# Rounding the first layer's feed-forward weights: a stage ahead of the token tiles, or between the first five slots

### What is the reference?

```python
def fp4_quant_dequant(x):                      # blocks of 16 along the last dim
    xb = x.reshape(shape[:-1] + (shape[-1] // BLOCK, BLOCK))
    scale = jnp.maximum(jnp.max(jnp.abs(xb), axis=-1, keepdims=True) / 6.0, 1e-12)
    xn = xb / scale
    idx = jnp.searchsorted(_MID, jnp.abs(xn))  # _GRID = 0, .5, 1, 1.5, 2, 3, 4, 6
    return (_GRID[idx] * jnp.sign(xn) * scale).reshape(shape)

def fp4_linear(x, w):
    return jnp.einsum('bsk,nk->bsn', fp4_quant_dequant(x), fp4_quant_dequant(w))

# _L0_ffn_ref: w_gate, w_up are (704, 256), w_down is (256, 704)
h = jax.nn.silu(fp4_linear(x, w_gate)) * fp4_linear(x, w_up)
return fp4_linear(h, w_down)

# reference
h = _L0_tok_ref(x, ...)
h = h + _L0_attn_ref(_layernorm(h), ...)
h = h + _L0_ffn_ref(_layernorm(h), w_gate, w_up, w_down)
h = h + _L1_attn_ref(_layernorm(h), ...)
h = h + _L1_ffn_ref(h, ...)
```

### What was edited?

The weight block is taken out. The convolution weights and the first input tile are loaded first, then gate, the small constants, the attention weights, up and down. Gate and up lie in 128 partitions by 1536 (the last group half filled), down in 128 by 1408. The steps of each weight's rounding are divided: scales on DVE, scaling on POOL, magnitude on ACT, two rounding operations on DVE, values on POOL; each step stands ahead of a slot or inside it, in slots 0 to 4. PE transposes gate and up ahead of slot 2 and down ahead of slot 4, into PSUM banks of the slots, and the high part (ACT) and the low part (DVE) are read from there. The four loads for the second layer move from the block to slot 5.

```diff
--- before
+++ after
-            graw, uraw = (tmp.enter_context(nc.sbuf_tensor(n, [WROWS, F0 // WROWS, DM], fp32)) for n in ("graw", "uraw"))
-            draw = tmp.enter_context(nc.sbuf_tensor("draw", [128, KC, F0], fp32))
-            gate_sb, up_sb = (tmp.enter_context(nc.sbuf_tensor(n, [128, KC, F0], fp32)) for n in ("gate_sb", "up_sb"))
...
-                    sp.dma_start(graw[:], gate_w.rearrange("(j p) k -> p j k", p=WROWS)).then_inc(wgate_loaded, 16)
-                    sp.dma_start(uraw[:], up_w.rearrange("(j p) k -> p j k", p=WROWS)).then_inc(wup_loaded, 16)
-                    sp.dma_start(draw[:], down_w.rearrange("(c p) k -> p c k", p=128)).then_inc(wdown_loaded, 16)
...
-                    sp.wait_ge(wload, 16 * n)
-
-                    for dst, src in (("wq_sb", wq), ("wk_sb", wk), ("wv_sb", wv), ("wo_sb", wo)):
-                        sp.dma_start(w1[dst][:], src.rearrange("(c p) n -> p c n", p=128)).then_inc(w1_loaded, 16)
...
-                    dve.wait_ge(wload, 16 * 12)
...
-                    fp4_quantize(dve, st, graw[:].rearrange("p j k -> p (j k)"), small, binade, WROWS, F0 // WROWS * DM)
-                    st.wait()
-                    dve.wait_ge(wup_loaded, 16)
-                    fp4_quantize(dve, st, uraw[:].rearrange("p j k -> p (j k)"), small, binade, WROWS, F0 // WROWS * DM)
-                    st.wait()
-                    dve.wait_ge(wdown_loaded, 16)
-                    fp4_quantize(dve, st, draw[:].rearrange("p c k -> p (c k)"), small, binade, 128, KC * F0)
-                    st.end()
-                    for n, ((hi, lo), full) in enumerate(((gate_w0, gate_sb), (up_w0, up_sb))):
-                        dve.wait_ge(whigh, n + 1)
-                        dve.tensor_tensor(lo[:], full[:], hi[:].bitcast(fp32), ALU.subtract).then_inc(wlow, 1)
...
-                    for n, (src, _, rows, cols) in enumerate(JOBS):
-                        pe.wait_ge(wquant, FP4_OPS * (1 + (n >= NG) + (n >= 2 * NG)))
-                        if n >= 2:
-                            pe.wait_ge(wcopied, n - 1)
-                        pe.transpose(WBANK[n % 2][0:cols, 0:rows], src, ident[0:rows, 0:rows]).then_inc(wtrans, 1)
-
-                @block.scalar
-                def _(act):
-                    for n, (_, dst, rows, cols) in enumerate(JOBS):
-                        act.wait_ge(wtrans, n + 1)
-                        act.activation(dst, WBANK[n % 2][0:cols, 0:rows], ACT.Copy).then_inc(wcopied, 1)
-                        if n == NG - 1 or n == 2 * NG - 1:
-                            act.wait_ge(wcopied, n + 1)
-                            (hi, _), full = ((gate_w0, gate_sb), (up_w0, up_sb))[n // NG]
-                            act.activation(hi[:], full[:], ACT.Copy).then_inc(whigh, 1)
...
+        wraw = {"gate": sb("graw", [128, GROUPS, DM]), "up": sb("uraw", [128, GROUPS, DM]), "down": sb("draw", [128, KC, F0])}
+        wflat = {n: t[:].rearrange("p j k -> p (j k)") for n, t in wraw.items()}
+        width = {"gate": GROUPS * DM, "up": GROUPS * DM, "down": KC * F0}
+        wsmall_t = {n: sb(f"{n}_small", [128, 3, width[n] // BLOCK]) for n in wraw}
+        wmag = {n: sb(f"{n}_mag", [128, width[n]]) for n in wraw}
+        LAST = F0 - 128 * (GROUPS - 1)
...
+        def slots(eng, slot, weights):
 
             for t in range(first):
+                weights(t)
                 slot(t, t % 2)
...
+                def weights(t):
+                    if t == 0:
+                        sp.dma_start(conv_sb[:], conv_w.rearrange("(c p) n -> p c n", p=128)).then_inc(wconv, 16)
+                        load(0, 0)
+                        for n, src in (("gate", gate_w), ("up", up_w)):
+                            rows = 128 * (GROUPS - 1)
+                            sp.dma_start(wraw[n][:, 0:GROUPS - 1, :], src[0:rows, :].rearrange("(j p) k -> p j k", p=128))\
+                                .then_inc(W[n]["loaded"], 16)
+                            sp.dma_start(wraw[n][0:LAST, GROUPS - 1, :], src[rows:F0, :]).then_inc(W[n]["loaded"], 16)
+                            if n == "gate":
+                                for dst, v in ((convb_bc, conv_b), (tokg_bc, tok_g), (tokb_bc, tok_b)):
+                                    sp.dma_start(dst[:], row_bc(v, 128)).then_inc(wsmall, 16)
+                                for dst, v in ((qb_col, q_b), (kb_col, k_b), (vb_col, v_b)):
+                                    sp.dma_start(dst[:], v).then_inc(wsmall, 16)
+                                for dst, v in ((q_sb, qkv_w[0]), (k_sb, qkv_w[1]), (v_sb, qkv_w[2])):
+                                    sp.dma_start(dst[:], v.rearrange("(c p) n -> p c n", p=128)).then_inc(wqkv, 16)
+                                sp.dma_start(outw_sb[:], out_w.rearrange("(c p) n -> p c n", p=128)).then_inc(wout, 16)
+                                sp.dma_start(outb_bc[:], row_bc(out_b, 128)).then_inc(wout, 16)
+                        sp.dma_start(wraw["down"][:], down_w.rearrange("(c p) k -> p c k", p=128)).then_inc(W["down"]["loaded"], 16)
+                    if t == 5:
+                        for dst, v in (("wq_sb", wq), ("wk_sb", wk), ("wv_sb", wv), ("wo_sb", wo)):
+                            sp.dma_start(w1[dst][:], v.rearrange("(c p) n -> p c n", p=128)).then_inc(w1_loaded, 16)
+
+                slots(sp, slot, weights)
...
                 def scores(t):
+                    if isinstance(t, int) and t == 1:
+                        pe.wait_ge(wfold, 6 + 2 * KC)
+                    if isinstance(t, int) and t == 2:
+                        pe.wait_ge(wlow, 4)
...
                 def qk_product(t):
+                    if isinstance(t, int) and t == 0:
+                        pe.wait_ge(wqkv, 16 * 3)
...
-                pe.wait_ge(wfold, 6 + 2 * KC)
-                pe.wait_ge(wcopied, len(JOBS))
-                pe.wait_ge(wlow, 2)
-                slots(pe, slot)
...
+                def weight_rows(n, c, bank):
+
+                    o = bank[:].rearrange("p a b -> p (a b)")
+                    for j in range(GROUPS):
+                        rows = 128 if j < GROUPS - 1 else LAST
+                        last = pe.transpose(o[:, 128 * j:128 * j + rows], wraw[n][0:rows, j, 128 * c:128 * (c + 1)],
+                                            ident[0:rows, 0:rows])
+                    last.then_inc(wtrans, 1)
+
+                def weights(t):
+                    if t == 0:
+                        pe.wait_ge(vones, 8)
+                        pe.wait_ge(wfold, 4)
+                    if t == 1:
+                        pe.wait_ge(wfold, 4 + KC)
+                        pe.wait_ge(wout, 32)
+                        for c in range(KC):
+                            last = pe.matmul(sc[:, 0, 0:DM], vb_wide[:, c, :], outw_sb[:, c, :], start=c == 0,
+                                             stop=c == KC - 1)
+                        last.then_inc(vbias, 1)
+                    if t == 2:
+                        pe.wait_ge(W["gate"]["ready"], 1)
+                        pe.wait_ge(S["PT_copied"], 1)
+                        weight_rows("gate", 0, pt)
+                        pe.wait_ge(S["att_step"], ATT)
+                        weight_rows("gate", 1, sc)
+                        pe.wait_ge(W["up"]["ready"], 1)
+                        pe.wait_ge(wlow, 1)
+                        weight_rows("up", 0, pt)
+                        pe.wait_ge(wlow, 2)
+                        weight_rows("up", 1, sc)
+                    if t == 4:
+                        pe.wait_ge(W["down"]["ready"], 1)
+                        pe.wait_ge(S["PT_copied"], 3)
+                        for c in range(KC):
+                            if c == 1:
+                                pe.wait_ge(whigh, 4 + 2)
+                            o = pt[:].rearrange("p a b -> p (a b)")
+                            for f, (b, w) in enumerate(F0C):
+                                last = pe.transpose(o[0:w, 128 * f:128 * (f + 1)], wraw["down"][:, c, b:b + w], ident[:])
+                            last.then_inc(wtrans, 1)
+
+                slots(pe, slot, weights)
...
                     copy(ln1T[:], tp[:, 0:256], "ln1T_copied")
+                    if isinstance(t, int) and t == 0:
+                        weight_magnitude("gate")
...
+                def weight_magnitude(n):
+                    act.wait_ge(W[n]["scaled"], 1)
+                    act.activation(wmag[n][:], wflat[n], ACT.Abs, scale=SLOPE).then_inc(W[n]["abs"], 1)
+
+                def weights(t):
+                    if t == 0:
+                        act.wait_ge(wsmall, 16 * 6)
+                        act.wait_ge(wfold, 5 + 2 * KC)
+                    if t == 1:
+                        weight_magnitude("up")
+                    if t == 2:
+                        for n in range(2 * KC):
+                            act.wait_ge(wtrans, n + 1)
+                            bank = (pt, sc)[n % 2][:].rearrange("p a b -> p (a b)")
```

(132 more changed lines are left out.)

98 lines of the change are left out of this document (14 added, 84 removed).

### What does the profiler show before the change?

The page is one execution under the profiler, slowest core; times in us unless marked ns, Lnnn a source line. Parts: engine busy times, 40 slices in busy tenths (PEclk is TensorE's granted clock), DMA queues, the critical chain, the costliest instruction groups (busy, mean ns, idle before and its releaser), DMA issues.

```text
span 4706.5 us, 119209 instructions
## 1 busy us (share of the span) xinstructions
PE 4435.2 (94%) x43016; PEld 3961.1 (84%) x43016; DVE 3343.0 (71%) x6915; ACT 2644.1 (56%) x5596; POOL 1951.6 (41%) x2582
## 2 busy tenths in 40 slices
PE   3999999999999966999999999999999999999997
PEld 2888888888888856899889889889889888988986
DVE  4888888888888863566666666666666666666665
ACT  2666666666666643455555555555555555555553
POOL 1455555555555532334334334334334334334333
PEclk9999999999999988999999999999999999999998
DMA  2000000000000010000000000000000000000000
GB/s 83 20 23 23 23 20 23 23 23 23 23 22 22 24 43 8 8 8 15 8 9 12 12 8 12 11 9 12 12 8 11 12 8 8 15 8 8 15 5 11
DMA packets 64944, 79.28 MB, mean 17 GB/s; under 512 B 8758, under 2 KB 51126, under 8 KB 64438
## 3 DMA queue, kind: packets, MB, share of 16 engines
q1 hardware_dynamic: 64566, 74.07, 5.4%
HBM read 49.40 MB, written 24.64 MB: 16 GB/s over the span
## 4 chain that ended last, share of the span: by engine, by line
PE 49%; issue 5%; DVE 3%; POOL 3%; ACT 2%; POOLq 0%; DVEq 0%; DMA 0%; ACTq 0%; SPq 0%
PE bA L938 10%; PE bA L939 8%; PE bA L940 8%; PE bS L1223 4%; PE bO L1245 2%; POOL sqs_lo L1638 2%; PE bB L938 2%; PE bA L1307 2%; PE bB L1208 2%; PE bB L1209 2%; PE bB L940 2%; PE bB L939 2%; DVE tanh_y L1524 1%; PE bT L1261 1%; PE bA L1308 1%
## 5 line engine op out<-in xcount | busy, mean ns | idle before, releaser
L1638 POOL TENSOR_TENSOR sqs_lo<-sq,sqs_hi 128x768 fp32r<-128x768 f32 x256 | 473.3, 1849 | 837.4 <-ACT sqs_hi L1358 833.6
L1449 DVE TENSOR_TENSOR qk_lo<-bA,qk_hi 128x384 fp32r<-128x384 f32 x512 | 283.6, 554 | 555.3 <-ACT qk_hi L1358 551.9
L1377 ACT ACTIVATE phi<-bB 128x768 f32<-128x768 f32 x256 | 207.9, 812 | 580.6 <-PE bB L1209 580.6
L1596 POOL TENSOR_TENSOR yT_lo<-tanh_y,yT_hi 128x384 fp32r<-128x384 f32 x256 | 258.0, 1008 | 509.5 <-ACT yT_hi L1358 509.5
L1358 ACT ACTIVATE qk_hi<-bA 128x384 fp32r<-128x384 f32 x512 | 251.1, 490 | 211.0 <-PE bA L940 211.0
L1459 DVE TENSOR_TENSOR aT<-bS,mask 128x1024 f32<-128x1024 f32 x256 | 311.2, 1216 | 1.1 <-PE bS L1228 1.1
L1367 ACT ACTIVATE sq<-bA 128x384 f32<-128x384 f32 x512 | 250.4, 489 | 63.4 <-DVE qk_lo L1449 63.3
L518 PE MATMUL bank<-down_sb,hqT 128*128 128x256 f32 x1128 | 278.7, 389 | 1.0 <-ACT hqT L600 1.0
L616 ACT ACTIVATE kblk<-gu,kb_masked,rowmask 128x128 f32<-128x128 f32 x752 | 270.7, 463 | 6.3 <-PE gu L542 6.3
L1407 ACT ACTIVATE pre<-bA,fc1b,fc1s 128x384 f32<-128x384 f32 x256 | 170.4, 666 | 176.7 <-PE bA L1308 176.7
L1307 PE MATMUL bA<-hT_lo,fc_w 128*128 128x384 f32 x512 | 209.8, 410 | 48.1 <-ACT pre L1407 43.4
(11 more groups left out here) (245 smaller groups left out, 15194.9 us busy)
## 6 DMA issues: line engine op xcount, KB each, us to landing
xT<-in_x SPq DMA_DIRECT2D x94, 256.0 KB, 2.6
h_scratch<-h SPq DMA_DIRECT2D x188, 64.0 KB, 1.9
hx<-h_scratch SPq DMA_DIRECT2D x32, 256.0 KB, 2.7
out<-res SPq DMA_DIRECT2D x32, 256.0 KB, 2.1
hx<-h_scratch SPq DMA_DIRECT2D x64, 64.0 KB, 2.5
out<-res SPq DMA_DIRECT2D x64, 60.0 KB, 1.8
q<-in_fc_q SPq DMA_DIRECT2D x2, 1024.0 KB, 6.6
wq_sb<-in_wq SPq DMA_DIRECT2D x1, 1024.0 KB, 4.9
```

The lines of the kernel that those rows point to most:

```text
L1449: dve.tensor_tensor(dst, src, hi.bitcast(fp32), ALU.subtract).then_inc(S[done], 1)
L1596: pool.tensor_tensor(yT[1][:, f % RING, :], tanh_y[f % 2][:], yT[0][:, f % RING, :].bitcast(fp32), ALU.subtract).then_inc(S["y_lo"], 1)
L1638: pool.tensor_tensor(sqs[1][:], sq[:], sqs[0][:].bitcast(fp32), ALU.subtract).then_inc(S["sq_lo"], 1)
```

### How long did it take before?

| | us |
|---|---|
| median of three runs | 4707.26 |
| the profiled execution's own time | 4708.4 |
| its span in the trace | 4706.5 |
| PE busy | 4435.2 (94%) |
| DVE busy | 3343.0 (71%) |
| ACT busy | 2644.1 (56%) |
| POOL busy | 1951.6 (41%) |

### Did it help?

The edit hardly moved the run time (-0.48%).

Over six runs the changed kernel takes 4683.64 us (4682.70 to 4688.81) against 4706.93 us (4704.36 to 4711.05) for the kernel before on the same chips: 23.3 us less, a ratio of 0.9952 with a 95% interval of 0.9942 to 0.9963. The profiled execution took 4682.7 us, its span in the trace is 4680.9 us (before 4708.4 and 4706.5).

A forecast was written before the change was run, and what follows sets the result against it. It took the kernel to be bound, where the change acts, by a serial chain before slot 0, not PE's work; 61 us gained less 2, 11, 5 and 5 lost made 38 us, so 4669 us, between 4657 and 4686.

The forecast's parts named there:

- The first read: DVE's first convolution read, slot 0: near 18 us instead of 78.82, 61 us gained, with convolution weights and first tile loaded first.
- the up scales and the gate rounding mostly fit, about 2 us lost: Slots 0 and 1: DVE has gaps (78.82 to 92.65 holds few short operations), so this weight work costs about 2 us.
- Ahead of slot 2: PE's 24 transposes, copies and low parts alternating over two banks, then down scales and POOL's down scaling: about 11 us lost.
- ahead of slot 3: The down magnitude, two rounding operations and POOL's values stand ahead of this slot: about 5 us lost.
- ahead of slot 4: Twelve transposes and four copies stand ahead of this slot: about 5 us lost.
- The prices: POOL at about 2.4 ns a column: 3.7 us per gate or up pass, 3.4 per down pass; PE's transposes 0.33 us each.
- The sum: Whole kernel: 61 - 2 - 11 - 5 - 5 = 38 us gained, giving 4669 us.
- The slots are already near 16 us apart, so little hides: Insertions ahead of slots 2 to 4: with slots already near 16 us apart, little of their cost hides.
- The feared other side: Insertions stall every engine 15 us in each of slots 1 to 4, moved second-layer loads delay slots 5 and 6: 4710 us.

### Why was the prediction right in direction and 15 us too hopeful?

**The main cause of the outcome.** The kernel got faster because the first slot no longer waited for the weight stage: it read its convolution 63 us earlier, at 15.77 us for 78.82. It got faster by only 23.3 us because the weight work then stood in the engines' fixed lists between the first slots and gave 35.7 us back by the sixth slot's read: with the rounding's arithmetic left out 18.4 of these 35.7 us went, and with the transposes and splits left out too another 14.9.

Of the 27.3 us left at the sixth read (131.51 for 158.84), the order of loads alone brought 10.7 (148.12 when only the loads were reordered), all the new weight work kept ahead of the first slot brought another 10.6 (137.49), and lying between the slots the last 6.0. The 10.6 us hold several things that no run took apart: three engines instead of one, half the rounding operations, fuller transposes and copies, and a first tile loaded early. The times agree on the first part only: beside the kernel before they fell by 12.0 us with the loads alone, by 14.5 with the new weight work kept ahead of the first slot and by 23.3 with the change, each with an interval of about 5 us to either side. By them lying between the slots is worth 8.8 us and the new stage 2.5. Which of these two is the larger stays open.

**The first read.** Forecast near 18 us, 61 us earlier; measured 15.77, 63 us earlier. Right.

**The step that failed: "the up scales and the gate rounding mostly fit, about 2 us lost" in slots 0 and 1.** The second read alone lost 10.8 us, 7.5 of them on DVE. The idle time that I counted on was there, but DVE could not use it: its list had an addition first that waited for a PE product, behind PE's work of slot 0, and DVE sat idle for 8.56 us to 31.22; then 9.2 us of weight work stood ahead of the read. With the addition moved behind that work and nothing else changed, the second read came at 34.19 for 40.38, the sixth 6.2 us earlier, and the kernel took 4679.78 us. The same work also cost more than its own rows: a rounding operation took 4.24 us for 1.70 beside a POOL operation on the same memory. The Trainium skill says of this, in "SBUF — State Buffer", section "Who interferes with whom", that a DVE instruction with two inputs in SBUF contends with a GpSimd (POOL) instruction that reads SBUF, and in "SBUF: two separate sides" that whoever starts first holds the shared ports for the whole instruction; the trace agrees (the DVE operation issued at 36.22 ended 1.6 us after POOL's end at 38.85). The other 3.3 us were lost ahead of the second slot's convolution: 1.28 us are ACT's table load at 18.37, which now stands on the chain of slot 0 and ran at 0.80 us beside idle engines before, and I put the rest down to the bias product, which now stands ahead of that convolution in PE's list (29.41 to 31.10). The kernel without the rounding's arithmetic, which has both, lost 3.1 us between the two reads; the one without any weight work, where the table load ran at 0.81 us, lost 2.2.

**Ahead of slot 2, forecast 11 us; ahead of slot 3, 5 us; ahead of slot 4, 5 us.** Measured at the reads 11.8, 6.6 and 5.6: right in size, ahead of slot 2 partly by luck. With the rounding's arithmetic left out that gap still lost 8.2 us, in transposes, copies and splits. The other 3.5 us are mostly a term that the forecast left out, the rounding of up inside slot 1: two small POOL operations stood behind it and took 1.61 and 2.04 us for 0.19 and 0.58, 2.9 us together. The prices were off too: a POOL pass over 1536 columns took 2.81 us and not 3.7, transposes 0.16 to 0.27 us each and not 0.33. Ahead of slot 3 DVE read 5 us after the convolution had ended, since it waited 2.94 us for ACT's magnitude of down and then rounded down. Ahead of slot 4 the loss is PE's list: its second transposes wait 3.56 us for a copy that ACT has behind others, and the convolution stands behind them. With the convolution issued ahead of the transposes that read came at 108.30 for 113.66, and the next one 3.3 us earlier.

**The sum.** The forecast was 38 us; the reads give 63.05 - 10.78 - 11.77 - 6.63 - 5.64 - 0.90 = 27.33 us, and 2 us more went until the last tile. The measured 23.3 us lie in the range, near its slow end. "The slots are already near 16 us apart, so little hides" was right, and should have been applied to slots 0 and 1 too. The feared other side (15 us given back in each of four slots) came to 9 us a slot, and the second-layer loads, moved to slot 5, held one later slot up by no more than 0.7 us (reads 17.99 us apart for 17.29).

**The clock.** PE's granted clock was 0.62 between 40 and 68 us, where PE was busy for 14.9 of 28 us, for 0.77 at worst before. By itself that does not stretch the slots: with all weight work left out it was 0.57 to 0.79 up to 60 us as well, and still the first six reads spanned 82.4 us, 2.4 more than before, 2.2 of them ahead of slot 1. But it has a small part in the weight slots. At a granted clock of 0.50 six transposes took 1.62 us ahead of slot 2, for 0.97 at 1.00; slot 2's convolution took 3.78 us for 1.99, but DVE's down scales ended 0.75 us after it, so that loss was mostly hidden. Ahead of slot 4, where the read does wait for the convolution, six transposes took 1.54 us for 0.87 and the convolution 2.81 us at 0.68. From these rows I estimate 0.7 us of the 11.8 and 1.5 of the 5.6. No run holds the clock and leaves the work, so this stays an estimate.

**What stays open.** The second layer ended 12 to 20 us sooner behind the last tile in the kernel without any weight work (3021.5 us for 3034 to 3042 in all others) with no edit to it; no run tells why. The 8 us between the others are also why times that differ by 3 or 4 us decide nothing here.

### What carries over to other kernels?

Idle time on an engine can be filled only if the work stands ahead of the instruction that the engine waits in: before moving work into a gap, find which wait makes the gap, and put the new work in front of it. Price the same operation on DVE and POOL from rows where both run, not from rows where one is alone. And try the reordering of loads by itself first: here it gave 10.7 of the 27 us at the sixth read, and 12 of 23 us in the time, with the slots left as they were.

### What did the runs show of the hardware?

- A DVE operation on 96 columns took 2.38 us for 0.21 when issued inside a POOL pass, and ended 0.06 us after it: small operations suffer most from the shared access, and this held for a one-input operation (the tensor-scalar) as for the two-input roundings.
- Not every DVE operation waits: a max reduction over 1536 columns, started at 17.16 us inside a POOL pass (16.01 to 18.82), took 1.75 us, as it does alone (1.74).
- The wait goes both ways: POOL's addition of one column took 1.61 us and its power 2.04 us behind DVE roundings of 1.7 us.
- ACT's table load took 1.28 us in both kernels, but began at 0.80 us before, long ahead of ACT's first activation at 40.01, and at 18.37 us after, right ahead of the first one at 19.67. No run was made to find what sets this.
